# Second attention of a two-layer tower: stack layout in DRAM, paired position reads, spacing of the batch products

### Which function is being tuned?

```python
pe = sinusoidal_pe(S, Dm)
xn = (x - mu) / jnp.sqrt(var + 1e-05) * ln_g + ln_b
q = (xn @ Wq + bq).reshape(B, S, H, dh)
k = (xn @ Wk + bk).reshape(B, S, H, dh)
v = (xn @ Wv + bv).reshape(B, S, H, dh)
p = (pe @ Wp).reshape(S, H, dh)
content = jnp.einsum('bihd,bjhd->bhij', q + u_bias, k)
pos = jnp.einsum('bihd,jhd->bhij', q + v_bias, p)
pos = _relative_shift(pos)
attn = jax.nn.softmax((content + pos) * scale, axis=-1)
head = jnp.einsum('bhij,bjhd->bihd', attn, v).reshape(B, S, Dm)
return head @ Wo + bo
```

### What does the change do?

- Each stack has in DRAM the layout that it has in SBUF. Each half is stored twice, once for each slot it fills (`stack_rows`, `twin`), and a stack is loaded by one DMA of 512 KB instead of eight of 64 KB. The same is done to the stack of p.
- The position scores are read back for two heads by one DMA, issued by ScalarE; SyncE only writes them.
- The copy of v into its blanked tile goes from ScalarE to GpSimd.
- The steps of the batch products stand farther apart, q + v is made before q + u, and LEAD, TURN_O, PROJECT_O and LAG are later. Some waits follow from that.
- The packing of the weight columns follows the new order of rows.

```diff
-        self.p_dram = nc.dram_tensor("a1_p", [2, CK, P, T], FP16, kind="Internal").ap()
+        self.p_dram = nc.dram_tensor("a1_p", [CK, 4, DH, H // 2, T], FP16, kind="Internal").ap()
...
         for ck in range(CK):
-            sp.dma_start(self.p_dram[:, ck, :, :].rearrange("q p t -> p q t"), self.p_part[:, :, ck, :]).then_inc(self.stored, 16)
-        sp.wait_ge(self.stored, 16 * (8 + CK))
+            for twin in range(2):
+                sp.dma_start(stack_rows(self.p_dram[ck], False, twin), self.p_part[:, :, ck, :]).then_inc(self.stored, 16)
+        sp.wait_ge(self.stored, 16 * (8 + 2 * CK))
...
+def stack_rows(half, query, twin):
+
+    pattern = "(s q) d j t -> s q (d j) t" if query else "(q s) d j t -> s q (d j) t"
+    return half.rearrange(pattern, s=2)[twin].rearrange("q p t -> p q t")
...
-    SPLIT_T, PROJECT_Q, PROJECT_K, PROJECT_V = 3, 5, 7, 9
-    STORE_Q, STORE_QV, STORE_K = 10, 11, 13
-    LOAD = 15
-    PRE = LOAD + 6
-    LEAD = PRE + 9
+    ROOT, RSTD, NORM, SPLIT_T, ADD_BIAS = 3, 4, 6, 8, 9
+    PROJECT_Q, PROJECT_K, PROJECT_V = 12, 16, 18
+    STORE_QV, STORE_Q, STORE_K = 16, 18, 21
+    LOAD_QV, LOAD_Q, LOAD_K = 20, 22, 25
+    PRE = 23
+    LEAD = PRE + 10
     PV = LEAD + 5
-    TURN_O, PROJECT_O = 59, 61
-    LAG = 62
+    TURN_O, PROJECT_O = 62, 68
+    LAG = 69
     assert PV + 3 + H - 1 < TURN_O
-    dram = {n: nc.dram_tensor(f"a1_{n}", [B, 2, CK, P, T], FP16, kind="Internal").ap() for n in ("q", "qv", "k")}
+    dram = {n: nc.dram_tensor(f"a1_{n}", [B, CK, 4, DH, H // 2, T], FP16, kind="Internal").ap() for n in ("q", "qv", "k")}
...
-        pos = [room.sb(f"pos{i}", [P, W]) for i in range(8)]
+        pos = [room.sb(f"pos{i}", [P, 2, W]) for i in range(4)]
...
-        def stack_load(engine, src_of, dst, kind, k, n):
-
-            par, slot = 1 - k // 4, 3 - k % 4
-            src = src_of(slot // 2 if kind in ("k", "p") else slot % 2)
-            engine.dma_start(dst[par * R + slot * DH:par * R + (slot + 1) * DH, :, :].rearrange("p (k j) n -> p k (j n)", k=CK),
-                             src.rearrange("k (two d j) t -> two d k (j t)", two=2, d=DH)[par]).then_inc(n, 16)
-
         @block.sync
         def _(sp):
             sp.dma_start(o_bias[:, :], a["a1_bo"]).then_inc(b_loaded, 16)
             for i, n in enumerate(("q", "k", "v", "o")):
                 for q in range(2):
                     sp.dma_start(w[n][q][:, :, :], w_dram[i, q]).then_inc(w_loaded, 16)
-            for k in range(8):
-                stack_load(sp, lambda q: p_dram[q], pstack, "p", k, p_loaded)
+            sp.dma_start(pstack[:, :, :].rearrange("p j t -> p (j t)"), p_dram.rearrange("k s d j t -> (k s d) (j t)")).then_inc(p_loaded, 16)
...
             def store(n, b):
                 for ck in range(CK):
-                    sp.dma_start(dram[n][bass.ds(b, 1), :, ck, :, :].rearrange("b q p t -> p (b q) t"),
-                                 part[n][:, :, ck, :]).then_inc(stored[n], 16)
-
-            def load(n, s, u, has, lag, parts):
-
-                if has(lag) and 0 <= (u - lag) % H < 8 // parts:
+                    for twin in range(2):
+                        half = dram[n][bass.ds(b, 1), ck].rearrange("b s d j t -> (b s) d j t")
+                        sp.dma_start(stack_rows(half, n != "k", twin), part[n][:, :, ck, :]).then_inc(stored[n], 16)
+
+            def load(n, u, has, lag):
+                if first(u, has, lag):
                     b = held(sp, has.per(lag, H))
                     c = (u - lag) % U // H
-                    at = (u - lag) % H * parts
-                    if at == 0:
-                        landed, freed = held(sp, b * 32 + 32), held(sp, b * H - H)
-                        wait(sp, stored[n], landed)
-                        wait(sp, p_ready if n == "qv" else s_ready, freed)
-                    for k in range(at, at + parts):
-                        stack_load(sp, lambda q: dram[n][bass.ds(b, 1), q].rearrange("b k p t -> (b k) p t"), stacks[n][c], n, k,
-                                   loaded[n][c])
+                    landed, freed = held(sp, b * 64 + 64), held(sp, b * H - H)
+                    wait(sp, stored[n], landed)
+                    wait(sp, p_ready if n == "qv" else s_ready, freed)
+                    sp.dma_start(stacks[n][c][:, :, :].rearrange("p j t -> p (j t)"),
+                                 dram[n][bass.ds(b, 1)].rearrange("b k s d j t -> (b k s d) (j t)")).then_inc(loaded[n][c], 16)
 
             def step(s, u, has):
                 if has(PRE + 1):
@@ -1670,31 +1667,20 @@
                     wait(sp, p_taken[v % 2], has.per(PRE + 1, 2) + 1)
                     sp.dma_start(pos_dram[v, 0:T * (T + 1)].rearrange("(p n) -> p n", p=P),
                                  raw[v % 4][:, :, :].rearrange("p t c -> p (t c)")).then_inc(p_out[v % 4], 16)
-                if has(PRE + 4):
-                    v = (u - PRE - 4) % U
-                    landed = held(sp, has.per(PRE + 4, 4) * 16 + 16)
-                    wait(sp, masked, s - PRE - 4 - 7)
-                    sp.wait_ge(p_out[v % 4], landed)
-                    sp.dma_start(pos[v % 8][:, :],
-                                 pos_dram[v, T:T * (T + 1)].rearrange("(p n) -> p n", p=P)).then_inc(p_in[v % 8], 16)
-                if first(u, has, STORE_Q):
-                    b = held(sp, has.per(STORE_Q, H))
-                    done = held(sp, b * 2 + 1)
-                    wait(sp, q_split, done)
-                    store("q", b)
-                if first(u, has, STORE_QV):
-                    b = held(sp, has.per(STORE_QV, H))
-                    done = held(sp, b * 2 + 2)
-                    wait(sp, q_split, done)
-                    store("qv", b)
+                for n, lag, of in (("qv", STORE_QV, 1), ("q", STORE_Q, 2)):
+                    if first(u, has, lag):
+                        b = held(sp, has.per(lag, H))
+                        done = held(sp, b * 2 + of)
+                        wait(sp, q_split, done)
+                        store(n, b)
                 if first(u, has, STORE_K):
                     b = held(sp, has.per(STORE_K, H))
                     done = held(sp, b + 1)
                     wait(sp, k_split, done)
                     store("k", b)
-                load("qv", s, u, has, LOAD, 4)
-                load("q", s, u, has, LOAD + 2, 2)
-                load("k", s, u, has, LOAD + 6, 2)
+                load("qv", u, has, LOAD_QV)
+                load("q", u, has, LOAD_Q)
+                load("k", u, has, LOAD_K)
...
+                if first(u, has, LEAD):
+                    v = item(u, LEAD)[0]
+                    b = has.per(LEAD, H)
+                    wait(pool, pv_done, (b - 1) * (H // GH))
+                    wait(pool, v_taken, b + 1)
+                    pool.tensor_tensor(vb[v // H][:, :, :, 0:DH], vs[v // H][:, :, :].rearrange("p t (h d) -> p t h d", h=H),
+                                       blank[:, :].unsqueeze(2).unsqueeze(3).to_broadcast([P, 2, H, DH]), ALU.add).then_inc(vb_in, 1)
...
-                    wait(pe, q_taken, has.per(PROJECT_K, H) + 1)
+                    b = has.per(PROJECT_K, H)
+                    wait(pe, q_taken, b + 1)
+                    wait(pe, a_taken, b - 2)
                     columns("k").then_inc(k_summed, 1)
                 if first(u, has, PROJECT_V):
                     wait(pe, k_taken, has.per(PROJECT_V, H) + 1)
@@ -1808,26 +1804,28 @@
                 if first(u, has, TURN_O):
                     b = has.per(TURN_O, H)
                     wait(pe, o_done, b * 2 + 2)
-                    wait(pe, v_taken, min(b + 4, B) if isinstance(b, int) else b + 4)
+                    wait(pe, q_taken, min(b + 4, B) if isinstance(b, int) else b + 4)
                     wait(pe, y_added, b)
                     turn(ao).then_inc(a_turned, 1)
                 if first(u, has, PROJECT_O):
-                    wait(pe, al_ready, has.per(PROJECT_O, H) + 1)
+                    b = has.per(PROJECT_O, H)
+                    wait(pe, al_ready, b + 1)
+                    wait(pe, v_taken, min(b + 4, B) if isinstance(b, int) else b + 4)
                     tokens(aT, "o").then_inc(y_summed, 1)
...
-                if first(u, has, LEAD):
-                    v, _, _ = item(u, LEAD)
-                    b = has.per(LEAD, H)
-                    if isinstance(b, int) and b < 2:
-                        act.wait_ge(vb_blank, 4)
-                    else:
-                        wait(act, pv_done, (b - 1) * (H // GH))
-                    wait(act, v_taken, b + 1)
-                    act.copy(vb[v // H][:, :, :, 0:DH],
-                             vs[v // H][:, :, :].rearrange("p t (h d) -> p t h d", h=H)).then_inc(vb_in, 1)
...
+                if has(PRE + 4) and (u - PRE - 4) % 2:
+                    v = (u - PRE - 4) % U
+                    landed = held(act, has.per(PRE + 4, 4) * 16 + 16)
+                    wait(act, masked, s - PRE - 4 - 7)
```

(63 more changed lines are left out.)

### Where does the old version spend its time?

The page is one execution under the profiler, slowest core; times in us unless marked ns, Lnnn a source line. Parts: engine busy times, 40 slices in busy tenths (PEclk is TensorE's granted clock), DMA queues, the critical chain, the costliest instruction groups (busy, mean ns, idle before and its releaser), DMA issues. The chain is left out here.

```text
span 2731.8 us, 55663 instructions
## 1 busy us (share of the span) xinstructions
PE 2016.9 (74%) x16858; PEld 1516.5 (56%) x16858; DVE 1624.5 (59%) x5987; ACT 1360.9 (50%) x2584; POOL 1026.8 (38%) x715
## 2 busy tenths in 40 slices
PE   0005799943677676477777778759989999999999
PEld 0002455522346665344444445448878888888888
DVE  6988677757538888266666666575323333333346
ACT  0016799943455554177767777633234433443332
POOL 4001999965117777533344334023600000000054
PEclk9999799976787877679888889859999999999999
DMA  9914788730600000499999999611256656665633
GB/s 376 419 39 133 207 217 222 211 118 0 205 4 1 0 0 0 121 292 292 269 274 266 280 282 280 201 50 41 84 210 233 227 215 229 237 233 215 220 104 109
DMA packets 255665, 485.95 MB, mean 178 GB/s; under 512 B 30385, under 2 KB 135218, under 8 KB 242482
## 3 DMA queue, kind: packets, MB, share of 16 engines
q1 hardware_dynamic: 237874, 413.17, 47.7%
q0 software_dynamic: 17664, 71.32, 7.6%
HBM read 337.05 MB, written 147.32 MB: 177 GB/s over the span
## 5 line engine op out<-in xcount | busy, mean ns | idle before, releaser
L2364 POOL DMA_INDIRECT m_y<-m_y_sorted,m_slots x64 | 64.1, 1002 | 669.4 <-issue 669.4
L2529 DVE SCALAR_TENSOR_TENSOR mb_full<-mb_u,mb_sg 128x512 f32<-128x512 f32 x152 | 105.1, 691 | 306.2 <-ACT mb_sg L2502 306.2
L1929 ACT ACTIVATE a_prob<-a_neg,a_nmax 128x256 f32<-128x256 f32 x512 | 233.3, 509 | 5.3 <-PE a_tp L1850 4.3
L512 PE MATMUL mb_g<-mb_xt,mb_wgu 128*128 128x256 f16 x1824 | 225.3, 274 | 8.0 <-DMA mb_wgu<-m_w_parts 5.4
L512 PE MATMUL mb_u<-mb_xt,mb_wgu 128*128 128x256 f16 x1824 | 225.2, 274 | 0.0
L869 ACT ACTIVATE a0a_prob<-a0a_neg,a0a_nmax 128x128 f32<-128x128 f32 (+1 forms) x512 | 202.2, 448 | 32.0 <-DVE a0a_nmax L928 20.8
L2012 DVE CUSTOM_DVE_ANT_0 a_neg<-a_sc,a_pos 128x256 f32<-128x256 f32 x512 | 191.9, 418 | 27.6 <-issue 25.4
L1850 PE MATMUL a_tp<-a_identf,a_prob 128*128 128x128 f32 x1024 | 188.9, 313 | 23.5 <-ACT a_prob L1929 23.5
L512 PE MATMUL mb_y<-mb_wdn,mb_act 128*128 128x256 f16 x1824 | 205.2, 273 | 0.0
L512 PEld LDWEIGHTS mb_g<-mb_xt,mb_wgu 128*128 128x128 f16 x1824 | 178.9, 98 | 29.7 <-issue 5.6
L512 PEld LDWEIGHTS mb_u<-mb_xt,mb_wgu 128*128 128x128 f16 x1824 | 179.1, 98 | 21.3
(11 more groups left out here) (381 smaller groups left out, 5030.7 us busy)
## 6 DMA issues: line engine op xcount, KB each, us to landing
mb_wgu<-m_w_parts SPq DMA_DIRECT2D x38, 2048.0 KB, 8.8
a_pos<-a_raw SPq DMA_DIRECT2D x256, 257.0 KB, 5.1
a_pos<-a_pos SPq DMA_DIRECT2D x256, 256.0 KB, 4.9
emb_ring<-in_table SPq DMA_DIRECT2D x58, 866.5 KB, 10.7
mb_wdn<-m_w_parts SPq DMA_DIRECT2D x38, 1024.0 KB, 5.7
a0a_raw<-in_m_w POOLq DMA_DIRECT2D x24, 1024.0 KB, 8.3
m_w_parts<-a0a_part POOLq DMA_DIRECT2D x24, 1024.0 KB, 5.3
m_x_sorted<-f0q_zero SPq DMA_DIRECT2D x1, 9728.0 KB, 31.7
```

Source lines behind the costliest of these rows:

```text
L512: last = pe.matmul(out, stationary(s, k), moving(m, k), start=j == 0, stop=j == len(pairs) - 1)
L1929: last = act.activation(prob[v % 2][:, t * T:(t + 1) * T], neg[v % 4][:, t * T:(t + 1) * T], ACT.Exp, bias=nmax[v % 4][:, t:t + 1], scale= ...
L2529: dve.scalar_tensor_tensor(full[j % 2][:, :, :], pu[j % 2][:, :, :], 1.0 / WSCALE, sg[j % 2][:, :, :], ALU.mult, ALU.mult).then_inc(a_done, 1)
```

### How fast was the old version?

| what | value |
|---|---|
| median of 3 runs | 2735.44 us (2733.89 to 2738.33) |
| the profiled execution | 2733.46 us, its span 2731.8 us |
| PE / DVE / ACT / POOL busy in the span | 74% / 59% / 50% / 38% |
| mean DMA rate over the span | 178 GB/s |
| 16-bit stack loads in 1240 to 1740 us | 308 issues of 64.0 KB |
| stack stores in 1240 to 1740 us | 72 issues of 128.0 KB |
| position writes and reads in 1240 to 1740 us | 208 and 208 issues, 257.0 and 256.0 KB |

### Faster or slower?

Run time went up by 1.0%.

The changed kernel took 2765.16 us (median of 4 runs, 2760.33 to 2769.77) beside 2736.89 us for the kernel before on the same chip: ratio 1.0104, 95% interval 1.0081 to 1.0127, some 28 us slower. Its profiled execution is the slowest of the four (2769.77 us); its span of 2768.1 us is 36.3 us more than before.

A forecast was written before the change was run, and what follows sets the result against it. The prediction took the DMA engines to bound the second attention: 40.7 us a batch against 37.8, about 46 us more over 16 batches, less give-back ("say 25 us"), plus about 2 us of lead at either end; 2752 us, range 2680 to 2800.

The forecast's parts named there:

- the sum: Second attention: 16 batches at 40.7 us of DMA work instead of 37.8, about 46 us more, less what comes back.
- the longer lead adds about 2 us at either end: Start and end of the second attention's pipeline: later LEAD priced as about 2 us at either end.
- The stage becoming DMA bound at 0.96: Second attention: DMA engines, already 96.1% busy, cannot follow the faster heads and set the pace, about 46 us more before give-back.
- 40.7 us of DMA work for a batch of 16 heads: Second attention: 36.9 us a batch plus 1536 more packets at 0.04 us over 16 engines.
- the 3.8 us forecast: Second attention: claimed rise of a batch's DMA work, from 36.9 to 40.7 us, through the doubled stores.
- The doubled stores: Second attention's stack stores: each half stored twice, 1536 more packets of 512 bytes a batch, estimated at 0.04 us each.
- The 36.9 us of the sum: Second attention: DMA work of a batch before the change, to which the additional store packets were added.
- 37.8: Second attention: us a batch of 16 heads before the change, from about 605 us for 256 heads.
- 46 less 25: Second attention: about 46 us more from DMA, less what better overlap and larger load packets give back, "say 25 us".
- The stalls that wider spacing removes: Second attention: TensorE's waits for GpSimd's split halves, some 4 us a batch, about 60 us in 16 batches, mostly removed.

### Why was the prediction right in its number and wrong in its mechanism?

**The outcome.** The change made the kernel some 28 us slower (ratio 1.0104). The forecast was 2752 us, in a range of 2680 to 2800, with 0.52 for slower. The time, 2765 us, lies in the range, on the side given the greater chance. That was luck: what made the kernel slower had no place in the sum, and 36 us that were missing nearly cancelled against some 29 us of gain that the sum did not let through.

**The main cause was not in the prediction.** PRE is the lag of a head's position product and LEAD that of its content product. The change moved LEAD from PRE + 9 to PRE + 10. That made the two products of a step use the same 64 rows of TensorE, where they had used opposite halves and run at the same time. A step's four products took 0.53 us instead of 0.33 at 2.4 GHz, 0.20 us more in each of the 246 steps that hold both, 49 us of TensorE's time. With the q + v and position stacks stored with their row halves exchanged and nothing else touched, the changed kernel went from 1.0104 to 1.0014 of before: 25 us of the 28. The same exchange with LEAD = PRE + 9 did the reverse, 0.9971 to 1.0055, 23 us. So about half of TensorE's added 49 us came out as time; the rest went into its idle time, which in 500 us was 134.0 us with the halves exchanged and 99.1 us in the changed kernel.

**The step that failed** is the sentence that the longer lead adds about 2 us at either end. It priced LEAD as a pipeline's length only. It also decides which halves of the rows meet in a step, and where the heads' work meets the batch products. The changed kernel with LEAD back at PRE + 9 gained 36 us (1.0104 to 0.9971). Of this, 23 to 25 us are the row half, and 12 to 13 us the lag itself with the order of the copies out of PSUM: 1.0014 to 0.9971 with the halves overlapping, 1.0104 to 1.0055 with them shared, nearly the same in both. With the position copies changed over between ScalarE and VectorE, so that again no engine had both copies of a step, the changed kernel was at 1.0085 against 1.0104, which is within the intervals. What the lag does beyond that was not isolated. With LEAD = PRE + 11 the products overlapped again and the changed kernel still took 28 us more than with PRE + 9, so the row half is not all that LEAD decides.

**The stage becoming DMA bound at 0.96: wrong in its size and its ceiling, not settled as a mechanism.** The prediction took a busy share of 0.96 at 280 GB/s for the limit, and 40.7 us of DMA work for a batch of 16 heads. The changed kernel with LEAD = PRE + 9 carried 314 and 318 GB/s in two stretches of 100 us, with the same doubled stores, and took 38.1 us a batch between the first and last score product. By an estimate from the queues' shares, a batch's DMA work rose from 37.0 to 38.7 us in the changed kernel, less than half of the 3.8 us forecast. The DMA engines did not set the changed kernel's pace alone: sharing the row halves made it 25 us slower while their share fell from 97.2% to 94.7%. A part in it they can have: every kernel with LEAD = PRE + 9, the kernel before too, stands at a share of 0.96 to 0.97 in these 500 us.

**The doubled stores: right in direction, too large in size.** The sum gave 46 us for them, at an estimated 0.04 us for a packet of 512 bytes, less what comes back. With each of its stack stores made twice, the kernel before took 21 us more (1.0078, interval 1.0055 to 1.0101); the queue's share there makes it some 0.02 us for such a packet. The 36.9 us of the sum also rest on 38.5 us a batch (13 batches in 500 us) and were set against 37.8. And the written terms do not reach the forecast: 46 less 25 with 2 to 4 us of lead is 2758 to 2760 us, and if 25 is what is left, 2762 to 2764. Nothing written accounts for the other 6 to 12 us.

**The stalls that wider spacing removes: right that they go, wrong in what they are worth.** TensorE's wait for GpSimd's split halves in 500 us fell from 29.1 us to none listed (output projection) and from 17.0 to 4.3 us (first projections). Waits for other engines came up in their place: 21.0 us for VectorE's normalised sums (a_ao) and 10.7 us for ScalarE's copy before the output projection (a_o_full). The prediction set the return at 60 us and let the DMA engines take all of it. An estimate of what spacing, single loads and ScalarE's reads bring together: the changed kernel with LEAD = PRE + 9 is at 0.9971 although the second stores alone cost 0.0078 in the kernel before, which leaves 0.0107, 29 us, if the two add. Which of them brings it was not run.

**In short, as ratios:** shared row half +0.009, the lag of one step more +0.004 to +0.005, second stores +0.008 (measured in the kernel before), the rest of the change about -0.011, which is no measurement but what is left when the others are taken off +0.010. So 36 us for row half and lag, which the prediction put at 2 us at either end, stood against some 29 us of gain, which it did not let through to the end.

### What carries over to other kernels?

When products of 64 rows run side by side, look after every change of a lag at which rows meet in a step: see whether their starts coincide in the trace, and if not, exchange the halves of one pair of operands, which added no instruction and no transfer here. A constant of a software pipeline is a phase as well as a length, so it deserves a run of its own when it is moved along with something else. A DMA share near 1 is not shown to be a ceiling of the rate until it is known what other transfers reach at the same share.

### What did the runs show of the hardware that was not expected?

- The share of busy time of the DMA engines read 0.97 at 278 GB/s in the kernel before and 1.01 at 318 GB/s in the changed kernel with LEAD = PRE + 9. Over 500 us a packet took 0.081 us at a mean of 1.47 KB in the first and 0.075 us at 1.43 KB in the second, whose stack loads have longer rows and whose position reads go through a second queue. Which of the two makes the difference was not run.
- Two products on the same 64 rows cost, against two on opposite halves, 0.20 us more for a step's four at 2.4 GHz (0.53 against 0.33 us) and 0.43 us at 1.2 GHz (0.96 against 0.53 us).
- Moving LEAD by one step in the kernel before cost 94 us, with TensorE's granted clock at 0.76 to 0.82 in five stretches instead of 0.85 to 0.91. With the row halves apart again 56 us of it were left, at a clock of 0.79 to 0.86. In both, TensorE waited for VectorE's normalised sums (a_ao), 43.3 and 50.1 us in 500 us, a wait that the kernel before does not list. How much of the 94 us is the clock and how much this wait was not isolated.
- In the changed kernel with each half stored once, loads of 128 and 256 KB whose source starts with a repetition of 2 made the whole kernel 16.5% slower than before, with the DMA engines at a share of 0.50 to 0.54.
